# Filling the attention stacks from SBUF in sixteen-row transfers, with the small rows issued by ScalarE

**Profiler page.** The page is one execution under the profiler, slowest core; times in us unless marked ns, Lnnn a source line. Parts: engine busy times, 40 slices in busy tenths (PEclk is TensorE's granted clock), DMA queues, the critical chain, the costliest instruction groups (busy, mean ns, idle before and its releaser), DMA issues. The chain is left out here.

```text
span 723.2 us, 5897 instructions
## 1 busy us (share of the span) xinstructions
PE 467.5 (65%) x1819; PEld 225.6 (31%) x1819; DVE 511.6 (71%) x904; ACT 269.5 (37%) x407; POOL 282.5 (39%) x208
## 2 busy tenths in 40 slices
PE   0413437988988574966667576766768378817990
PEld 0201102223333433322222222222225246616870
DVE  1861845887843567979999997999997747792430
ACT  0220304555655160788432233433330633411320
POOL 5730000100000405249685574766751720024872
PEclk9955755999999775858998788999999659955995
DMA  7143352130000001344333224233102940021234
GB/s 196 31 110 105 97 127 72 22 69 2 2 1 1 15 0 15 56 77 108 87 79 67 59 80 136 69 87 74 44 0 95 385 108 0 1 58 29 44 43 69
DMA packets 33989, 49.18 MB, mean 68 GB/s; under 512 B 9368, under 2 KB 21665, under 8 KB 32033
## 3 DMA queue, kind: packets, MB, share of 16 engines
q1 hardware_dynamic: 26870, 40.13, 20.5%
q0 software_dynamic: 4784, 7.22, 5.4%
q10 hardware_dynamic: 2306, 1.48, 0.7%
HBM read 41.03 MB, written 8.67 MB: 69 GB/s over the span
## 5 line engine op out<-in xcount | busy, mean ns | idle before, releaser
L586 POOL TENSOR_TENSOR drive<-dtx,b_row 128x1024 f32<-128x1024 f32 x64 | 150.5, 2357 | 76.0 <-DVE state L1114 66.2
L1503 PE MATMUL ps<-read_out,id_f 128*128 128x512 f32 x256 | 133.7, 647 | 69.1 <-DVE read_out L1124 69.1
L1114 DVE TENSOR_TENSOR_SCAN state<-ps,drive 128x1024 f32<-128x1024 f32 x64 | 145.9, 2280 | 5.3 <-ACT ps L786 5.3
L786 ACT ACTIVATE ps<-dt,a_neg 128x511 f32<-128x511 f32 x128 | 82.9, 681 | 132.6 <-DVE state L1114 123.6
L1023 DVE TENSOR_REDUCE nmax<-ps 128x1 f32<-128x512 f32 x128 | 82.8, 687 | 49.7 <-PE ps L1359 48.4
L1503 PEld LDWEIGHTS ps<-read_out,id_f 128*128 128x128 f32 x256 | 47.0, 200 | 147.4 <-DVE read_out L1124 111.0
L720 ACT ACTIVATE probs_mem<-ps 128x1024 f32<-128x1024 f32 x64 | 62.8, 1024 | 57.6 <-PE ps L1377 56.8
L1124 DVE TENSOR_TENSOR read_out<-state,ps 128x1024 f32<-128x1024 f32 x64 | 76.3, 1193 | 0.2 <-PE ps L1488 0.2
L1359 PE MATMUL ps<-k_stack,q_stack 99*128 99x512 bf16 x128 | 56.2, 451 | 27.9 <-DMA k_stack<-cb_row 14.3
L1377 PE MATMUL ps<-q_stack,k_stack 102*128 102x512 bf16 x128 | 41.1, 411 | 14.3 <-DMA q_stack<-nmax_row 14.1
L514 POOL TENSOR_SCALAR vare<-mv 128x4 f32<-128x4 f32 x20 | 4.9, 243 | 101.2 <-DVE mv L881 100.7
(11 more groups left out here) (260 smaller groups left out, 791.9 us busy)
## 6 DMA issues: line engine op xcount, KB each, us to landing
b_row<-b_d SPq DMA_DIRECT2D x32, 512.0 KB, 4.9
w_sb<-w SPq DMA_DIRECT2D x8, 1024.0 KB, 12.9
part_d<-qk_part SPq DMA_DIRECT2D x3, 768.0 KB, 6.7
probs_mem<-key_d SPq DMA_DIRECT2D x4, 512.0 KB, 6.5
q_stack<-part_d SPq DMA_DIRECT2D x3, 384.0 KB
k_stack<-part_d SPq DMA_DIRECT2D x3, 384.0 KB
odd_d<-zero_sb SPq DMA_DIRECT2D x1, 1024.0 KB, 5.2
route_d<-xn SPq DMA_DIRECT2D x1, 1024.0 KB, 5.3
```

The source lines that it names most:

```text
L586: nc.gpsimd.tensor_tensor(drive[:, u % 4, :].rearrange("p (k n) -> p k n", n=N), dtx[:, :, b * N:(b + 1) * N], b_row[:, u // 2 % ROW_PAIRS ...
L786: ins = nc.scalar.activation(ps[:, 2 * (u % 2) + half, 1:], dt[:, half, b * N + 1:(b + 1) * N], ACT.Exp, scale=a_neg[:, half, n:n + 1])
L1114: nc.vector.tensor_tensor_scan(state[:, u % 4, :], ps[:, 2 * (u % 2):2 * (u % 2) + 2, :].rearrange("p k n -> p (k n)"), drive[:, u % 4, :] ...
L1503: ins = mm(ps[:, 4 + half, :], id_f[:], read_out[:, u % 4, half * N:(half + 1) * N], start=False, stop=True, skip_group_check=True)
```

**Old kernel.**

| what | us |
|---|---|
| time, median of 3 runs | 724.26 |
| lowest and highest run | 722.35, 724.41 |
| profiled execution, its own time | 724.99 |
| its span | 723.2 |
| busy: TensorE matmul, VectorE, GpSimd, ScalarE | 467.5, 511.6, 282.5, 269.5 |
| row maxima on VectorE (L1023), busy, idle before | 82.8, 49.7 |
| score matmuls (L1359), busy, idle before | 56.2, 27.9 |
| exponential's matmuls (L1377), busy, idle before | 41.1, 14.3 |

**Computes.**

```python
q = (x @ q_w.T + q_b).reshape(b, n, H, HD)          # b=4, n=512, H=8, HD=16
k = (x @ k_w.T + k_b).reshape(b, n, H, HD)
v = (x @ v_w.T + v_b).reshape(b, n, H, HD)
scores = jnp.einsum('bnhd,bmhd->bhnm', q, k) / jnp.sqrt(jnp.float32(HD))
scores = scores + col_bias.T[None, :, None, :]       # one bias per head and key column
attn = jax.nn.softmax(scores, axis=-1)
out = jnp.einsum('bhnm,bmhd->bnhd', attn, v).reshape(b, n, d)
h = h + out @ o_w.T + o_b
```

**Patch.** The twelve blocks of a batch's stacks (six terms, q and k) are each filled by one SBUF-to-SBUF transfer from `qk_part`, in the order in which the parts are cast; there is no DRAM tensor between. ScalarE's wait before it overwrites a `qk_part` buffer is now for the stack of two batches earlier. The bias rows and the maxima rows are issued by ScalarE right after its copies. SyncE's twelve weight loads for the scan layer stay behind the second maxima copy.

```diff
--- before.py
+++ after.py
@@ -36,9 +36,7 @@
 K_PART = (0, 1, 2, 0, 1, 0)
 NTERM = len(Q_PART)
 
-Q_RUNS = ((0, 3, 0, 0), (3, 2, 1, 0), (5, 1, 2, 0))
-K_RUNS = ((0, 3, 0, 1), (3, 2, 0, 1), (5, 1, 0, 0))
-STACK_LOADS = len(Q_RUNS) + len(K_RUNS)
+STACK_LOADS = 2 * NTERM
 ROW_CB = NTERM * HD
 ROW_MAX = ROW_CB + 3
 ROWS_A, ROWS_B = ROW_MAX, ROW_MAX + 3
@@ -318,7 +316,6 @@
         moe.close()
 
         key_d = dram("key_d", [EDGES], F16)
-        part_d = dram("part_d", [B, 2, 3, P, N], BF16)
 
         b_d = dram("b_d", [DS, T])
         route_d = dram("route_d", [T, ROUTE])
@@ -336,7 +333,6 @@
         turned, xT_done = sem("turned"), sem("xT_done")
         qkv_full, v_read = sem("qkv_full"), sem("v_read")
         part_cast, part_rest, parts_done = sem("part_cast"), sem("part_rest"), sem("parts_done")
-        parts_out = [sem(f"parts_out{b}") for b in range(B)]
         stack_in = [sem(f"stack_in{b}") for b in range(B)]
         ones_in, row_in = sem("ones_in"), sem("row_in")
         cb_parts, cb_turned, cb_rows, cb_in = sem("cb_parts"), sem("cb_turned"), sem("cb_rows"), sem("cb_in")
@@ -392,18 +388,18 @@
 
         def load_stacks(queue, b):
 
-            queue.wait_ge(parts_done, b + 1)
-            queue.dma_start(part_d[b].rearrange("s j p n -> p s j n"), qk_part[:, b % 2]).then_inc(parts_out[b], 16)
-            queue.wait_ge(parts_out[b], 16)
             if b >= 3:
                 queue.wait_ge(expo_full, (b - 2) * H * 2)
-            for dst, side, runs in ((q_stack, 0, Q_RUNS), (k_stack, 1, K_RUNS)):
-                for first, count, part, step in runs:
-                    src = part_d[b, side, part:part + 1 + step * (count - 1)].rearrange(
-                        "c (e h) n -> c e (h n)", e=HD)
-                    if not step:
-                        src = src.to_broadcast([count, HD, H * N])
-                    queue.dma_start(dst[first * HD:(first + count) * HD, b % 3], src).then_inc(stack_in[b], 16)
+            for part in range(3):
+                if part < 2:
+                    queue.wait_ge(part_cast, 2 * b + part + 1)
+                else:
+                    queue.wait_ge(parts_done, b + 1)
+                for dst, side, parts in ((k_stack, 1, K_PART), (q_stack, 0, Q_PART)):
+                    for c in range(NTERM):
+                        if parts[c] == part:
+                            queue.dma_start(dst[c * HD:(c + 1) * HD, b % 3],
+                                            qk_part[:, b % 2, side, part, :]).then_inc(stack_in[b], 16)
 
 
         @block.sync
@@ -434,25 +430,14 @@
             sp.dma_start(wg_sb[:], wg0).then_inc(ffn_in, 16)
             sp.dma_start(bg_sb[:], bg0).then_inc(ffn_in, 16)
             load_stacks(sp, 0)
-
-            sp.wait_ge(cb_rows, 1)
-            for k in range(3):
-                sp.dma_start(k_stack[ROW_CB:ROW_CB + 3, k].rearrange("j h (t n) -> j (h t) n", n=P),
-                             cb_row[:]).then_inc(cb_in, 16)
             load_stacks(sp, 1)
             load_stacks(sp, 2)
 
-            for g in range(UNITS // G):
-
-                sp.wait_ge(bank_read, BANK_USE["turn_max", g, 0] + 1)
-                b, g0 = g // NG, g % NG * G
-                sp.dma_start(q_stack[ROW_MAX:ROWS_B, b % 3, g0:g0 + G].rearrange("j h (t n) -> j (h t) n", n=P),
-                             nmax_row[:, g % 2, :]).then_inc(max_in[g % 2], 16)
-                if g == 1:
-                    for dst, src in ((win_sb, w_in), (cw_sb, conv_w), (cvb_sb, conv_b), (wx_sb, w_x),
-                                     (pick_sb, c_pick), (wdt_sb, w_dt), (bdt_sb, b_dt), (a_sb, a_log),
-                                     (ds_sb, d_skip), (wout_sb, w_out), (gamma_sb, gamma), (beta_sb, beta)):
-                        sp.dma_start(dst[:], src).then_inc(mamba_in, 16)
+            sp.wait_ge(bank_read, BANK_USE["turn_max", 1, 0] + 1)
+            for dst, src in ((win_sb, w_in), (cw_sb, conv_w), (cvb_sb, conv_b), (wx_sb, w_x),
+                             (pick_sb, c_pick), (wdt_sb, w_dt), (bdt_sb, b_dt), (a_sb, a_log),
+                             (ds_sb, d_skip), (wout_sb, w_out), (gamma_sb, gamma), (beta_sb, beta)):
+                sp.dma_start(dst[:], src).then_inc(mamba_in, 16)
 
             def rows_of(k):
 
@@ -671,7 +656,7 @@
                 link(nc.scalar.activation(qk[:, b % 2, 1, :], ps[:, QKV_BANK[b] + 1, :], ACT.Identity,
                                           bias=kb_sb[:]))
                 if b >= 2:
-                    act.wait_ge(parts_out[b - 2], 16)
+                    act.wait_ge(stack_in[b - 2], 16 * STACK_LOADS)
                 nc.scalar.copy(qk_part[:, b % 2, :, 0, :], qk[:, b % 2]).then_inc(part_cast, 1)
                 act.wait_ge(part_rest, b + 1)
                 nc.scalar.copy(qk_part[:, b % 2, :, 1, :], qk_rest[:]).then_inc(part_cast, 1)
@@ -684,6 +669,11 @@
             xT_copy(3)
             act.wait_ge(cb_turned, 1)
             nc.scalar.copy(cb_row[:], ps[0:3 * H * TB, 7, 0:P // 2].bitcast(BF16)).then_inc(cb_rows, 1)
+            act.wait_ge(cb_rows, 1)
+            for k in range(3):
+                act.dma_start(k_stack[ROW_CB:ROW_CB + 3, k].rearrange("j h (t n) -> j (h t) n", n=P),
+                              cb_row[:]).then_inc(cb_in, 16)
+
             def silus(b):
                 act.wait_ge(xz_full, 2 * b + 1)
                 for half in range(NH):
@@ -712,6 +702,11 @@
                             act.wait_ge(max_in[k % 2], 16 * (k // 2))
                         nc.scalar.copy(nmax_row[:, k % 2, :],
                                        ps[0:3 * G * TB, 7, 0:P // 2].bitcast(BF16)).then_inc(bank_read, 1)
+                        act.wait_ge(bank_read, BANK_USE[piece] + 1)
+                        b, g0 = k // NG, k % NG * G
+                        act.dma_start(
+                            q_stack[ROW_MAX:ROWS_B, b % 3, g0:g0 + G].rearrange("j h (t n) -> j (h t) n", n=P),
+                            nmax_row[:, k % 2, :]).then_inc(max_in[k % 2], 16)
                     if kind == "prob":
                         g, hh = k // G, k % G
                         if hh == 0 and j == 0 and g >= 2:
```

**Forecast.** It took attention to be bound first by transfers, not an engine. Bias rows minus 8 us, maxima rows minus 12.9, clock 1 to 2 gained, ScalarE issues plus 1: net minus 21 us, 703 us, range 695 to 714 us.

**After the run.** The kernel now needs 1.5% less time.

The changed kernel took 712.01 us (median of 4 runs, 710.89 to 714.67), beside 724.09 us (722.35 to 724.41) for the kernel before. The ratio is 0.9849, with a 95% interval of 0.9818 to 0.9881: faster by 12 us. The predicted 703 us was 9 us too low; the range of 695 to 714 us held.

The account below looks back on a forecast made before the run.

Parts of the forecast that it names:

- The rows stand on SyncE's queue behind the stacks: At attention's start: bias rows' issues wait behind batch 0's DRAM round trip, maxima rows behind 1.5 MB of stack, idling TensorE.
- The change removes the DRAM write, 6.7 us a batch: In filling the stacks: the DRAM write goes, 6.7 us a batch, and half of each stack leaves after the first cast.
- The wait of 12.9 us for the maxima rows goes: Before the first exponential matmul: maxima rows land 3 to 5 us after their copy, before TensorE wants them; minus 12.9 us.
- The first score matmul comes 8 us earlier: At attention's start: bias rows leave at 50.5 us, land at about 55 to 57 us beside batch 1's stack; minus 8 us.
- 12 to 14 us for a batch's 1.5 MB in 1 KB pieces: Stack transfers: estimated from the DRAM write's 768 KB in 6.7 us; batch 0 in by about 48 us, before the bias rows.
- ScalarE pays about 0.8 us an issue, mostly in idle time: On ScalarE: ten or so added row issues at about 0.8 us each, mostly inside its idle time; plus 1 us.
- the forecast's other outcome: Small pieces share DMA engines badly, stacks stall TensorE, ScalarE issues take 2.7 us each: about 730 us; chance of slower 0.05.
- 1 to 2 us from the clock: On TensorE: less idling may give 1 to 2 us of clock.

**Why the prediction was right in direction and 9 us too low.**

The main cause of the gain: in the kernel before, two of a batch's six stack loads read one block repeatedly (three copies of one, two of another), and those went on alone, on two or three of the 16 DMA engines, when the other loads were in (their tail). At 99 to 107 us only 0.18 of the engines' time was used, 66 GB/s, while TensorE and VectorE stood still. The trace's records of single DMA packets say the same: in the tail of batch 1's loads, from 75 to 80 us, exactly three packets were in flight for 96% of the time. With nothing changed but these two loads split into single blocks, 707.8 us was measured beside 723.1 us for the kernel before (ratio 0.9797, 0.9756 to 0.9838). That is at least what the whole change brought, with DRAM, 8 KB rows, the merged k loads and SyncE's order all kept; in that kernel 16 or more packets were in flight throughout 45 to 49 us. It is not the repeated reading of one block either: the twelve single loads read each block as often and left no tail. The Trainium skill has the rule for this in "DMA: Bandwidth & Descriptors", section "Why a DMA increments its semaphore by 16 and not by 1": a transfer is shared by the largest number of engines up to 16 that divides the outermost dimension of both its sides. By it a leading repeat of three gives three engines, a repeat of two gives two, and the k blocks, which lie one behind another, use all 16; the shares of 0.17 to 0.19 of 16 engines in three tails (2.7 to 3.0) and the packets in flight agree.

The prediction named neither these loads nor the engines they ran on. The rewrite split them in passing, and that is why the time fell into the stated range; in this the prediction was lucky.

Step by step:

- **The rows stand on SyncE's queue behind the stacks.** True as a description of the timeline, wrong as the cause. With only the rows moved to ScalarE's queue the kernel took 721.4 us (ratio 0.9957): the bias rows, alone on their queue, were followed by the first score matmul 12.4 us after their last issue, and TensorE still waited 6.33 us for the maxima rows. What was in the way were engines, not a queue. The packet records of that kernel show it: from 55 to 60 us 73 of the bias rows' 256 B packets moved, and at none of them were more than two of the stack's 8 KB packets in flight, though three or more were in 48% of that time. So the rows took turns with the repeating loads on the very engines of the tail. The bias and maxima rows go to three partitions. The same page's rule gives such a transfer three engines, and it says of the queues of SyncE and ScalarE that a transfer on fewer than 16 takes the lowest-numbered. The packet counts agree, though the records do not number the engines.
- **The change removes the DRAM write, 6.7 us a batch.** Not what helped. With the write kept and the stacks loaded from DRAM in twelve single loads, the kernel took 710.7 us with 8 KB rows (ratio 0.9832) and 712.8 us with 1 KB pieces (ratio 0.9851), beside 712.0 us (0.9849) for the change.
- **The wait of 12.9 us for the maxima rows goes.** Right, and of that size: from the first score matmul to the first exponential one it took 46.5 us before and 33.4 us after. With the direct stacks and the rows left on SyncE, TensorE did not stand idle for the maxima rows either, so it is the stacks' half that did it. That kernel took 706.8 us (ratio 0.9768), with the first exponential matmul at 94.77 us, not 98.67 us: moving the rows to ScalarE gained nothing beside the direct stacks.
- **The first score matmul comes 8 us earlier.** This is the term of the sum that failed: it came 0.9 us later (65.29 us, before 64.40 us). The sum took 3 to 5 us for the bias rows' landing beside batch 1's stack, and left the start of the bias rows where it was. But two batches of direct stacks kept the DMA engines busy from about 35 to 62 us. The gather that the bias is made from landed after 7.2 us instead of 3.0 us, so the bias rows were ready 3.8 us later, and they needed 7.9 us from their last issue to the matmul. With batch 1's stack held back until the bias rows were in, these 7.9 us became 3.2 us, the start 59.55 us and the kernel 708.5 us. The 8.9 us between -8 and +0.9 are about the 9 us by which the prediction was too low; the small terms below, one of them gain and one cost, roughly cancel.
- **12 to 14 us for a batch's 1.5 MB in 1 KB pieces.** Nearly right: with batch 1 held, batch 0 was issued from 33.76 us and the engines fell idle at about 48.5 us, 14.7 us. That it came so near is partly luck: the estimate scaled the 6.7 us of the DRAM write, but most of that time is not spent on moving (for batch 0 all packets of the write started within 2.5 us), while the stack's blocks moved at 113 GB/s. The estimate was of one batch alone; the second right behind it was not put into the sum.
- **ScalarE pays about 0.8 us an issue, mostly in idle time.** Right: about 0.73 us each for the eight issues of maxima rows, 3.06 us for the three of bias rows, and the part after the first exponential matmul is as long as before (612.0 and 612.3 us). The 2.7 us an issue of the forecast's other outcome were a misreading: SyncE's 8.26 us for three were two issues under 0.8 us and one of 6.66 us, and with the repeating loads split the same three took 2.39 us on the same queue.
- **1 to 2 us from the clock.** Not seen. The granted clock was 0.50 (1.2 GHz) from 93 to 111 us in both kernels: in the kernel before with TensorE mostly idle there, in the changed one with TensorE busy about 8 us of each 9. The shorter idle time alone did not bring the high level back.

**What to carry to other kernels.**

Look at the busy share of the DMA engines during a wait that a transfer ends. A share of one or two tenths with data still flowing was here the sign of transfers that ran on three of 16 engines. Cutting them into loads of 16 rows brought 15 us here; another queue for the transfers behind them brought 3 us. A small transfer on a queue of its own still shares the engines; where its landing starts a stage, hold large prefetches until it is in. Before crediting a rewrite with its purpose, undo its parts one at a time: here splitting two loads, one constant in the code, did all that leaving out DRAM was meant to do.

**What the runs showed of the hardware beyond that.**

Blocks of 16 partitions are written at about 120 GB/s with the DMA engines busy throughout, and it is the same whether 1 KB pieces come from SBUF (113 to 122 GB/s in the changed kernel) or from DRAM, as in the stretches of the kernel with twelve loads from DRAM, cut to 1 KB pieces (last three columns: granted clock, mean busy share of the DMA engines, GB/s):

```profile
66.00:75.00 9.00, 7.24 (x31) 3.64 (x29) 4.80 (x8) 2.31 (x3) 0.00 (x0) 0.97 1.16 124
```

The write of 768 KB to DRAM in pieces of the same 1 KB ran at 335 to 349 GB/s in its busiest half microseconds, in the kernel before. So pieces of 1 KB do not by themselves hold the engines at 120 GB/s; but that write read from 128 partitions and went the other way. Whole 8 KB rows hardly did better, as from 45 to 50 us in the kernel with twelve whole loads:

```profile
45.00:50.00 5.00, 1.03 (x5) 0.66 (x5) 4.27 (x10) 2.02 (x3) 0.00 (x0) 0.50 1.06 131
```

Nor is a single engine at its limit there. An 8 KB packet took 0.32 us (median) with three in flight, from 75 to 80 us in the kernel before, and 1.04 us with 16 or more in flight, from 45 to 49 us with the repeating loads split: over five times as many packets in flight moved 129 GB/s where three moved 57 GB/s.

The Trainium skill, "SBUF — State Buffer", section "Door 1: The DMA port swizzle", says that the rate depends on how many of 16 ports the partitions reach, and gives about 109 GB/s for partitions 0 to 15, which reach four. The measured 113 to 131 GB/s are near it and somewhat above; that loads of neighbouring blocks overlap may be why. No run here changed the number of partitions, so this stays open.
